# A wavelet convolution block with vector quantization: sum and difference of the upper bands on VectorE, their mean squares and two code parts on ScalarE, and the stages' turns placed anew

**Profiler page.** One profiled execution on the slowest core, in us unless ns is written; L12 is line 12 of the kernel. 1 busy time (PEld: TensorE's weight loads), 2 busy tenths in 40 slices (PEclk: granted clock), 3 DMA queues, 4 the chain that ended last, 5 costly groups with the idle time before them and its releaser, 6 DMA issues.

```text
span 2154.8 us, 19938 instructions
## 1 busy us (share of the span) xinstructions
PE 1990.7 (92%) x5232; PEld 953.4 (44%) x5232; DVE 1815.9 (84%) x3963; ACT 1064.3 (49%) x2018; POOL 1305.6 (61%) x1315
## 2 busy tenths in 40 slices
PE   6999999999999999999999999999999999995653
PEld 3444445444445445444454444444454444442221
DVE  4312699988999899988999899998999889888995
ACT  4414654457346554547345563557445663443330
POOL 2001268664777467674776467773776567674886
PEclk9999999999999999999999999999999999996555
DMA  5000012111111111111111111111111011110111
GB/s 204 15 10 5 20 31 48 24 36 31 39 35 29 40 31 44 30 27 41 37 38 29 40 27 42 34 26 38 37 44 26 22 23 32 29 27 21 35 38 30
DMA packets 80385, 76.30 MB, mean 35 GB/s; under 512 B 29200, under 2 KB 62608, under 8 KB 80016
## 3 DMA queue, kind: packets, MB, share of 16 engines
q1 hardware_dynamic: 45776, 50.78, 8.5%
q0 software_dynamic: 32768, 16.84, 5.1%
q10 hardware_dynamic: 1728, 7.41, 0.9%
HBM read 41.36 MB, written 16.78 MB: 27 GB/s over the span
## 4 chain that ended last, share of the span: by engine, by line
PE 65%; DVE 24%; ACT 6%; issue 2%; POOL 1%; DMA 1%; SPq 1%; POOLq 0%; DVEq 0%; ACTq 0%
PE ring L618 55%; DVE idx L1049 8%; PE score L562 8%; DVE top L1045 8%; ACT hf L808 2%; DVE br L933 2%; PE score L505 2%; ACT yst L742 1%; ACT ha L691 1%; DVE ha L933 1%; POOL vqc L1141 1%; DVE bands L899 1%; DMA yst<-yl 1%; DVE br L939 1%; DVE st L888 1%
## 5 line engine op out<-in xcount | busy, mean ns | idle before, releaser
L1141 POOL DMA_INDIRECT vqc<-in_codebook,idx x1024 | 999.0, 976 | 448.3 <-DVE idx L1049 254.3
L618 PE MATMUL ring<-hf,w_sb 128*128 128x512 f32 x1824 | 892.0, 604 | 2.9 <-ACT hf L793 2.9
L562 PE MATMUL score<-cst,yst 98*128 98x512 f32 x1024 | 743.6, 731 | 81.6 <-DVE idx L1049 61.0
L1045 DVE MAX8 top<-score 128x8 f32<-128x512 f32 x1024 | 694.5, 684 | 57.7 <-PE score L562 54.1
L1049 DVE FIND_INDEX8 idx<-top,score 128x8 uint32<-128x512 f32 x1024 | 704.2, 690 | 0.0
L618 PEld LDWEIGHTS ring<-hf,w_sb 128*128 128x128 f32 x1824 | 348.8, 192 | 312.9 <-issue 289.7
L742 ACT CAST yst<-bands 32x256 fp32r<-32x256 f32 x1024 | 411.8, 402 | 99.1 <-PE score L562 85.9
L562 PEld LDWEIGHTS score<-cst,yst 98*128 98x128 f32 x1024 | 205.9, 203 | 389.7 <-DVE idx L1049 254.6
L618 PE MATMUL ring<-ha,w_sb 128*128 128x512 f32 x768 | 372.9, 595 | 0.5 <-DVE ha L933 0.5
L703 ACT ACTIVATE z<-ring,prm 128x512 f32<-128x512 f32 x144 | 99.0, 687 | 264.8 <-PE ring L618 228.7
L618 PE MATMUL ring<-hb,w_sb 128*128 128x512 f32 x480 | 228.7, 594 | 0.0
(11 more groups left out here) (102 smaller groups left out, 1368.4 us busy)
## 6 DMA issues: line engine op xcount, KB each, us to landing
xnat<-in_x SPq DMA_DIRECT2D x128, 128.0 KB, 2.8
yst<-yl SPq DMA_DIRECT2D x512, 32.0 KB
vqc<-in_codebook,idx POOLq DMA_INDIRECT x1024
out<-vqc SPq DMA_DIRECT2D x128, 128.0 KB, 2.4
w_sb<-in_weights ACTq DMA_DIRECT2D x1, 1920.0 KB, 8.0
w_sb<-in_weights ACTq DMA_DIRECT2D x3, 384.0 KB, 11.5
w_sb<-in_weights ACTq DMA_DIRECT2D x1, 1152.0 KB, 14.3
w_sb<-in_weights ACTq DMA_DIRECT2D x1, 960.0 KB, 5.4
```

What stands on the lines that cost most here:

```text
L562: nc.tensor.matmul(score[BANK["tile", t]][:, :], yst[0:KST, j % 2, g, wp], cst[0:KST, :], start=True, stop=True).then_inc(s_tile, 1)
L618: t = nc.tensor.matmul(ring[GBANK[key]][:, :, :], w_sb[:, SLOTS[n, m, kind, ky], :], own(source(n, m, kind), half, slice(PAD + di, PAD + d ...
L1045: nc.vector.max(top8[:, t % 4, :], score[BANK["tile", t]][:, :]).then_inc(s_top, 1)
L1141: nc.gpsimd.indirect_dma_start(vqc[:, c % 2, w * CH:(w + 1) * CH], None, codebook[:, :], bass.IndirectOffsetOnAxis(idx[:, c % 2, k, 0:1], ...
```

**Timings so far.**

- median of 3 runs: 2154.14 us (2153.7 to 2154.8)
- profiled execution, its own time: 2156.6 us
- its span: 2154.8 us
- TensorE busy: 1990.7 us, 92%
- VectorE busy: 1815.9 us, 84%
- ScalarE busy: 1064.3 us, 49%
- GpSimd busy: 1305.6 us, 61%
- chain that ended last: TensorE 65%, VectorE 24%, ScalarE 6%

**Reference program.**

```python
x = x + _L0_conv_ref(_gn(x), ...)       # convolutions on the Haar bands
x = x + _L1_conv_ref(_gn(x), codebook)  # nearest code of 512

def _L0_conv_ref(x, w15, ..., bhf):
    LL, LH, HL, HH = _dwt_haar(x)
    hf = jnp.concatenate([LH, HL, HH], axis=-1)
    x1 = _lrelu(_conv(_lrelu(_conv(hf, w15, b15)), w25, b25))   # 5x5
    x2 = _lrelu(_conv(_lrelu(_conv(hf, w13, b13)), w23, b23))   # 3x3
    x3 = _lrelu(_conv(_lrelu(_conv(hf, w12, b12)), w22, b22))   # 2x2
    y = x1 + x2 + x3
    for each of wd1, wd2, wd3:
        y = _lrelu(_conv(y, w, b, dil=2))
    phf = jax.nn.sigmoid(_conv(y, wca, bca)) * hf
    z = _conv(jnp.concatenate([LL, phf], axis=-1), wcb, bcb)    # then a batch norm
    pLL = z * jax.nn.sigmoid(z)
    phf2 = _conv(phf, whf, bhf)
    return _idwt_haar(pLL, phf2, HL, HH)

def _L1_conv_ref(x, codebook):
    dists = x_sq - 2.0 * (xf @ codebook.T) + c_sq
    return codebook[jnp.argmin(dists, axis=1)]
```

**Change tried.** The sum and difference of the bands HL and HH move from GpSimd to VectorE, and from behind product 54 of the plan to product 92. The upper bands' variance was taken by four BN statistics, an aggregate and two small operations on VectorE at product 66. Now ScalarE sums the scaled squares of the two bands at product 100, and VectorE adds the two sums at product 112. The edge copies on ScalarE move from products 32, 38 and 44 to 56, 62 and 68. Of the code matrix's parts, two casts move from VectorE to ScalarE. Turns of the statistics, the transform, the split of the pixels into high and low parts, and the add of the gathered codes move by some tiles; w15 joins the list of layers that are emptied at once and around which fewer tiles are put.

```diff
-CHAIN = ("w25", "wd1", "wd2", "wd3")
+CHAIN = ("w15", "w25", "wd1", "wd2", "wd3")
-            if t == TILES - 8:
+            if t == TILES - 9:
                 turns.append(("mean1",))
-            if t == TILES - 6:
+            if t == TILES - 4:
                 turns.append(("var1",))
-XDELAY = 3
+XDELAY = 2
-NORMAL_AT = TILES - 4
+NORMAL_AT = TILES - 2
...
-    for i in range(LEAD + 12, len(plan) - REAR):
-        if ("spread",) in at.get(i, []):
-            dve = max(dve, pe) + 5 * PASS
+    for i in range(LEAD + 11, len(plan) - REAR):
+        if ("upper",) in at.get(i, []):
+            dve = max(dve, pe) + 4 * PASS
...
-    at = {LEAD: [("mean2",)], LEAD + 4: [("var2",)], LEAD + 8: [("bias2",)],
-          **{EDGING + 6 * m: [("edge", m)] for m in range(3)}, EDGING + 22: [("upper",)], EDGING + 34: [("spread",)]}
+    at = {LEAD: [("mean2",)], LEAD + 4: [("var2",)], LEAD + 7: [("bias2",)],
+          56: [("edge", 0)], 62: [("edge", 1)], 68: [("edge", 2)],
+          92: [("upper",)], 100: [("square",)], 112: [("spread",)]}
...
+            def code_parts(v):
+                hh, lo = slice(0, 2 * CH), slice(2 * CH, 3 * CH)
+                act.wait_ge(s_cbs, v + 1)
+                nc.scalar.copy(chigh[lo, :], cbs[lo, :]).then_inc(s_high, 1)
+                nc.scalar.copy(cst[hh, :], cbs[hh, :]).then_inc(s_high, 1)
+            def squares(b, par):
+                act.wait_ge(s_upper, b + 1)
+                wait(act, s_agg[1], b)
+                for n, band in enumerate((hsum[:, :, :], raw(par, HH))):
+                    wait(act, s_square, 2 * b + n)
+                    nc.scalar.activation(br[0][:, :, :], band, ACT.Square, scale=(2 * JN * ROWS) ** -0.5,
+                                         accum_out=sq[:, n:n + 1]).then_inc(s_square, 1)
...
                         for j in range(2):
                             high(v, 1 - par, j)
+                        code_parts(v)
...
-                        if k == JTILES // 2 and j + 2 < JN:
+                        if k == 0 and j + 2 < JN:
                             high(v, 1 - par, j + 2)
...
+            def upper(b, par):
+                dve.wait_ge(s_side, b + 1)
+                dve.wait_ge(s_hfw, 6 * (b + 1))
+                wait(dve, s_band, b)
+                nc.vector.tensor_tensor(hsum[:, :, :], raw(par, HL), raw(par, HH), ALU.add).then_inc(s_up, 1)
+                dve.wait_ge(s_up, b + 1)
+                nc.vector.tensor_tensor(raw(par, HH), raw(par, HL), raw(par, HH), ALU.subtract).then_inc(s_upper, 1)
             def upper_spread(b, par):
                 base = ESTEP * b
-                dve.wait_ge(s_upper, b + 1)
-                for h in range(2):
-                    js = slice(h * HALF, (h + 1) * HALF)
-                    nc.vector.bn_stats(sth[:, h, :], hsum[:, js, :].rearrange("p j i -> p (j i)"))
-                    t = nc.vector.bn_stats(sth[:, 2 + h, :], raw(par, HH)[:, js])
-                after(t, s_de, base + 1)
-                after(nc.vector.bn_aggr(mvh[:, :], sth[:, :, :]), s_de, base + 2)
-                after(nc.vector.scalar_tensor_tensor(out=hsq[:, :], in0=mvh[:, 0:1], scalar=mvh[:, 0:1],
-                                                     in1=mvh[:, 1:2], op0=ALU.mult, op1=ALU.add), s_de, base + 3)
+                dve.wait_ge(s_square, 2 * (b + 1))
+                after(nc.vector.tensor_tensor(hsq[:, :], sq[:, 0:1], sq[:, 1:2], ALU.add), s_de, base + 1)
...
                 dve.wait_ge(s_cbs, v + 1)
-                nc.vector.tensor_copy(cst[hh, :], cbs[hh, :])
-                after(nc.vector.tensor_copy(chigh[lo, :], cbs[lo, :]), s_dq, base + 1)
+                dve.wait_ge(s_high, 2 * v + 1)
                 nc.vector.tensor_tensor(cst[lo, :], cbs[lo, :], chigh[lo, :], ALU.subtract)
...
+                dve.wait_ge(s_high, 2 * v + 2)
                 nc.vector.tensor_copy(cst[bb, :], brest[bb, :]).then_inc(s_parts, 1)
...
-                        if t % JTILES == JTILES // 2 and t // JTILES + 2 < JN:
+                        if t % JTILES == 2 and t // JTILES + 2 < JN:
                             low(v, 1 - par, t // JTILES + 2)
...
-                        if t % CTILES == 5 and t > CTILES:
+                        if t % CTILES == 11 and t > CTILES:
                             add(v, t // CTILES - 1)
```

More of the change, by code:

```diff
@@ L343, in conv_vq_kernel @@
         st2 = sb("st2", [P, 4, 6])
-        sth = sb("sth", [P, 4, 6])
-        mvh = sb("mvh", [P, 2])
+        sq = sb("sq", [P, 2])
         hsq = sb("hsq", [P, 1])
@@ L419, in conv_vq_kernel @@
         s_up = sem("s_up")
+        s_square = sem("s_square")
+        s_high = sem("s_high")
         s_dh = sem("s_dh")
@@ L839, in body @@
                         normal_edge(b, par, step[1])
+                    elif conv and what == "square":
+                        squares(b, par)
                     elif conv and what == "wside":
@@ L947, in branch_sum @@
                     .then_inc(s_sum, 1)
-            ESTEP, LSTEP, QSTEP = 4, 4, 1 + 2 + 1 + 3
+            ESTEP, LSTEP, QSTEP = 2, 4, 1 + 2 + 1 + 2
+            def upper(b, par):
[5 more added lines that the diff above has]
+                nc.vector.tensor_tensor(raw(par, HH), raw(par, HL), raw(par, HH), ALU.subtract).then_inc(s_upper, 1)
             def upper_spread(b, par):
                 base = ESTEP * b
-                dve.wait_ge(s_upper, b + 1)
-                for h in range(2):
-                    js = slice(h * HALF, (h + 1) * HALF)
-                    nc.vector.bn_stats(sth[:, h, :], hsum[:, js, :].rearrange("p j i -> p (j i)"))
-                    t = nc.vector.bn_stats(sth[:, 2 + h, :], raw(par, HH)[:, js])
-                after(t, s_de, base + 1)
-                after(nc.vector.bn_aggr(mvh[:, :], sth[:, :, :]), s_de, base + 2)
-                after(nc.vector.scalar_tensor_tensor(out=hsq[:, :], in0=mvh[:, 0:1], scalar=mvh[:, 0:1],
-                                                     in1=mvh[:, 1:2], op0=ALU.mult, op1=ALU.add), s_de, base + 3)
+                dve.wait_ge(s_square, 2 * (b + 1))
+                after(nc.vector.tensor_tensor(hsq[:, :], sq[:, 0:1], sq[:, 1:2], ALU.add), s_de, base + 1)
                 nc.vector.tensor_scalar(hvar[:, :], hsq[:, :], resid[par][:, :], resid[par][:, :],
@@ L1027, in bias2 @@
                 base = QSTEP * v + 4
-                hh, lo, bb = slice(0, 2 * CH), slice(2 * CH, 3 * CH), slice(3 * CH, KST)
+                lo, bb = slice(2 * CH, 3 * CH), slice(3 * CH, KST)
                 dve.wait_ge(s_cbs, v + 1)
-                nc.vector.tensor_copy(cst[hh, :], cbs[hh, :])
-                after(nc.vector.tensor_copy(chigh[lo, :], cbs[lo, :]), s_dq, base + 1)
+                dve.wait_ge(s_high, 2 * v + 1)
                 nc.vector.tensor_tensor(cst[lo, :], cbs[lo, :], chigh[lo, :], ALU.subtract)
                 dve.wait_ge(s_bias, v + 1)
-                after(nc.vector.tensor_copy(chigh[bb, :], score[2][bb, :]), s_dq, base + 2)
+                after(nc.vector.tensor_copy(chigh[bb, :], score[2][bb, :]), s_dq, base + 1)
                 after(nc.vector.scalar_tensor_tensor(out=brest[bb, :], in0=chigh[bb, :], scalar=pmask[bb, 0:1],
                                                      in1=score[2][bb, :], op0=ALU.mult, op1=ALU.add),
-                      s_dq, base + 3)
+                      s_dq, base + 2)
+                dve.wait_ge(s_high, 2 * v + 2)
                 nc.vector.tensor_copy(cst[bb, :], brest[bb, :]).then_inc(s_parts, 1)
@@ L1083, in body @@
                         normal1(b + 1, 1 - par)
+                    elif conv and what == "upper":
+                        upper(b, par)
                     elif conv and what == "spread":
@@ L1164, in attend @@
                         .then_inc(s_phf, 1)
[L1166 to L1173, removed]
             def body(b, par, conv, quant, nxt):
@@ L1183, in body @@
                             low(v, 1 - par, j)
-                    elif conv and what == "upper":
-                        upper(b, par)
                     elif quant and what == "tile":
                         t = step[1]
-                        if t % JTILES == JTILES // 2 and t // JTILES + 2 < JN:
+                        if t % JTILES == 2 and t // JTILES + 2 < JN:
                             low(v, 1 - par, t // JTILES + 2)
```

**Estimate beforehand.** TensorE and VectorE were taken as both close to full, with VectorE's early work and ScalarE's hold-ups deciding. About 2 us in each of seven full rounds, 14 us, plus under 1 us in the last, gave 2140 us, between 2120 and 2159.

**After the run.** New time over old: 0.9776, so faster.

The kernel after takes 2106.24 us, the median of 4 runs (2105.62 to 2106.65), against 2154.47 us for the kernel before on the same chips: a ratio of 0.9776, with a 95% interval of 0.9759 to 0.9793. That is 48 us less.

A forecast was written before the change was run, and what follows sets the result against it.

The forecast's parts named there:

- the four statistics and the edge copies leave the chain: Early stretch: statistics, 2.4 us together, leave the chain for good; ScalarE's edge copies, 6.4 us, move to a later place.
- the sum allowed 2 us a round for everything: Full rounds: about half of the 4.5 us bound taken as gain, 2 us in each of seven, 14 us.
- TensorE's standing from 1000 to 1050 us bounds the gain at about 4.5 us a round: Crowded stretch: TensorE stands still for 4.5 us with VectorE at 93%, taken as the most a round could gain there.
- half of it would come: Of the bound of about 4.5 us a round, about half, 2 us, was taken for each of seven full rounds.
- GpSimd loses two long passes, which were not on the chain.: Upper bands' sum and difference leave GpSimd; said to be off the chain, with no gain priced for it.
- 1.2 us less work a round on VectorE: VectorE's net a round: statistics and casts of 0.83 and 0.42 us lost, two passes of 2.8 us together taken up.
- VectorE's 3 us of room in mid-stage is used up.: From 1100 to 1163 us: 2.8 us of passes fill the room, stalling TensorE 2 us a round, 2168 us; slower chance 0.18.

The follow-up runs named there:

- run 85: Not a follow-up run: the words say that the two passes run 85 us behind the scaling of the codes; no kernel or time belongs to them.

**Why the kernel is 48 us faster and the prediction said 14.**

The prediction had the direction and the place, and too small a size: 2140 us, with 2120 as the low end, against a measured 2106.2 us.

**The main cause.** In the kernel before, VectorE fell behind in the first 70 us of every full round, and TensorE stood waiting for code indices: in the fifth image's round 1.85 us behind a VectorE pass that GpSimd's passes held up, 2.6 us behind the upper bands' statistics, and then it ran 3.4 us at half clock. The change takes the statistics and GpSimd's two passes out of that stretch, and puts the bands' work where VectorE's lateness holds nobody; none of these waits is left. From w22 to the first half of w15 a round takes 47.2 us in place of 52.1, and the full round 237.6 in place of 244.6 us; seven rounds make 49 us. From the scaling of the codes to the first half of w15 in that round, first before, then after (window, its length, then TensorE's busy time):

```profile
983.50:1088.10 104.60, 100.07 (x276) 49.54 (x275) 97.60 (x214) 54.77 (x114) 68.40 (x68) 0.98 0.15 36
```

```profile
961.80:1060.80 99.00, 98.43 (x278) 49.27 (x278) 93.72 (x210) 58.91 (x122) 65.29 (x67) 1.00 0.15 36
```

This part is 5.6 us shorter: TensorE stands for 0.6 us in place of 4.5, and about 1.7 us of loss at half clock (half of 3.4 us, an estimate) is gone. With GpSimd's two passes cut short in the kernel before, it took 15.4 us less, and the first of the two waits was gone; with the statistics cut short it took 17.1 us less, and the second wait's larger part was gone. With the upper bands' work and the edge copies put back to their old places in the kernel after, 21.2 of the 48 us were lost again. These shares come from single edits on either side and need not add up to 48.

**That the four statistics and the edge copies leave the chain.** Right for the statistics: they alone cost 17.1 us over the kernel, the 2.4 us a round that the chain showed, where the sum allowed 2 us a round for everything. For the edge copies it is half shown. Put back early in the kernel after, they cost 14.2 us, 2.0 us a round out of the 6.4 us that they held of the chain. But that comes by a TensorE wait of 1.3 us, and a second one of 0.5 us, which the kernel before does not have at that place; their price there was not measured.

**That TensorE's standing from 1000 to 1050 us bounds the gain at about 4.5 us a round, and that half of it would come.** This is the step that failed. All of the standing went, not half: the stretch gave 5.6 us a round, not 2. And the standing was no bound, for two reasons. It cost clock as well. Right behind that window, after 3.5 us with 0.94 us of work, the granted clock fell to half for 3.4 us, by the estimate 1.7 us lost. Before has eight such stretches, about 13.6 us, and after none. That part was in the trace of before: the clock reads 0.97 over the 52 us from 1036 us. Busy time hides it, because matmuls at half clock count as busy. And the closing stretch, from wd3 to the next round's codes, in which the prediction saw no gain, is 1.6 us a round shorter. Seven times the bound would have given about 2123 us, so the measured 2106.2 us lies beyond the bound itself.

**"GpSimd loses two long passes, which were not on the chain."** They were not, and yet they cost 15.4 us. While GpSimd ran the add of the gathered codes and the upper bands' sum, a pass of VectorE for the leaky ReLU that needs 0.67 us took 3.78 us, and so in six of the seven full rounds. The chain books that time to VectorE's line, so it looks like VectorE's own work. Only the mean of the group (1090 ns, against 743 ns for the same operation into another tile, hb) gave it away. I also counted 1.2 us less work a round on VectorE; its busy time fell by 8.9 us in the fifth image's round, 6.5 us of it not work but hold.

**The turns were left out of the sum.** With the turns of the transform and the first norm's statistics put back to their old tiles, the kernel after took 15.5 us more, because the transform's last pass then met GpSimd's product and was held for 2.5 us, with TensorE waiting 1.9 us behind it and the clock falling in some rounds. Against the kernel before, the closing stretch is 1.6 us a round shorter, 11 us in seven rounds.

**"VectorE's 3 us of room in mid-stage is used up."** This was the forecast way to a slower kernel, at 2168 us, beyond the stated range itself. It did not happen. The two passes run 85 us behind the scaling of the codes, which is ahead of the stretch (from 116 us behind it) in which the prediction counted the 3 us. With the sum and difference back on GpSimd at their new place, VectorE 2.4 us a round lighter, the kernel took 2107.9 us, not less than 2106.2. So the engine of these passes hardly matters there; the places of the bands' work and the edge copies do.

**What stays open.** The moved casts of the code matrix, the squares on ScalarE against statistics on VectorE at the new place, the later add of the gathered codes and w15's new treatment in the plan were not tried alone. With GpSimd's passes cut, 43.0 of the 60.9 us by which VectorE's passes exceed the shortest of their shape are left, mostly holds beside other passes of GpSimd; what these cost was not tried. Nor were GpSimd's passes and the statistics cut together.

**What to carry to other kernels.**

Where two engines are nearly full, ask in which stretch of the round one waits for the other, and move work out of that stretch, even onto the fuller engine: 2.4 us of VectorE's passes cost nothing that was seen in mid-stage, and the bands' work at its old places cost 21 us. Before pricing a move off GpSimd, look for elementwise groups on VectorE whose mean lies far above their usual time, and put GpSimd's passes beside them in the timeline. When a stall of the matmul engine is to go, look in the clock records for a half-clock stretch behind it, and add that to its price.

**What the runs showed of the hardware.**

- A VectorE pass can be held through two GpSimd instructions in a row: 3.78 us for 0.67 us of work, across an add of 1.27 us and the whole of a sum of 2.36 us behind it. It was let through before the third, the difference.
- What a hold costs went by its place: one of 1.65 us in mid-stage, some 85 to 90 us behind the codes, came with a round 0.3 us longer, and with 2.3 of the 3.1 us taken away in the early stretch the round was 2.5 us shorter.
- Short stalls were enough for the clock: 3.5 us with 0.94 us of work were followed by 3.4 us at 1.2 GHz. The length of a wait alone did not decide it: with the old turns in the kernel after, the same wait of 1.9 us stood in five rounds, and the clock fell behind it in three. The kernels with the edge copies early, and with all of the bands' work early, whose longest TensorE wait was 1.4 us in the first six full rounds, show no such stretch in them.
